# Scan layer: the state's last column copied by ScalarE, spreads ahead of loads, B loads released earlier; in the quantized MLP one ReLU block of three on ScalarE

**Trace summary.** One profiled execution on the slowest core, in us unless ns is written; L12 is line 12 of the kernel. 1 busy time (PEld: TensorE's weight loads), 2 busy tenths in 40 slices (PEclk: granted clock), 3 DMA queues, 4 the chain that ended last, 5 costly groups with the idle time before them and its releaser, 6 DMA issues. The chain is left out here.

```text
span 9843.2 us, 158806 instructions
## 1 busy us (share of the span) xinstructions
PE 7560.3 (77%) x38534; PEld 4012.6 (41%) x38534; DVE 7685.6 (78%) x10627; ACT 5994.3 (61%) x9862; POOL 6224.4 (63%) x5957
## 2 busy tenths in 40 slices
PE   7999999999565777777777777777777777777665
PEld 5777777777342232332323233232222223222244
DVE  4555555564895888888888888888888888888898
ACT  3544444444564666666666666666666666666465
POOL 0111111110784888888888888888888888888787
PEclk9999999999766888888888888888888888888666
DMA  2120221210322444444444444444444444444322
GB/s 40 33 39 14 38 39 27 38 26 13 92 93 76 130 126 134 124 137 129 130 134 126 135 124 136 131 128 135 127 135 125 134 133 127 136 125 133 97 92 89
DMA packets 759906, 979.87 MB, mean 100 GB/s; under 512 B 295737, under 2 KB 394810, under 8 KB 759450
## 3 DMA queue, kind: packets, MB, share of 16 engines
q1 hardware_dynamic: 759450, 975.39, 35.2%
HBM read 664.61 MB, written 109.05 MB: 79 GB/s over the span
## 5 line engine op out<-in xcount | busy, mean ns | idle before, releaser
L1285 DVE TENSOR_TENSOR_SCAN mamba_state<-mamba_ps,mamba_carry,mamba_inflow 128x512 f32<-128x512 f32 x3072 | 3732.2, 1265 | 170.1 <-ACT mamba_ps L1425 166.5
L1576 POOL TENSOR_TENSOR mamba_state<-mamba_state,mamba_c_all 128x1536 f32<-128x1536 f32 x1024 | 3522.9, 3440 | 188.2 <-POOL mamba_carry L1571 188.2
L1425 ACT ACTIVATE mamba_ps<-mamba_spread,mamba_a_neg 128x512 f32 (+1 forms) x3072 | 1976.4, 682 | 841.9 <-DVE mamba_state L1285 724.3
L1665 PE MATMUL mamba_ps<-mamba_state,mamba_fold 128*64 128x512 f32 x6144 | 1676.4, 645 | 87.2 <-POOL mamba_state L1576 87.2
L482 POOL COPY conv_staged<-conv_wide 64x240 f32 x640 | 285.3, 446 | 2109.9 <-PE conv_ps L506 1712.1
L1555 POOL TENSOR_TENSOR mamba_inflow<-mamba_spread,mamba_b_all 128x512 f32<-128x512 f32 x1024 | 1301.9, 1271 | 197.2 <-DMA mamba_spread<-mamba_raw 197.2
L1269 DVE TENSOR_TENSOR mamba_inflow<-mamba_spread,mamba_ps 128x1024 f32<-128x1024 f32 x1024 | 1250.3, 1221 | 156.7 <-DVE mamba_state L1285 50.0
L1619 PE MATMUL mamba_ps<-mamba_u_t,mamba_w_taps 96*64 96x512 f32 x2304 | 873.8, 719 | 364.2 <-ACT mamba_u_t L1361 213.1
L408 ACT ACTIVATE conv_slope<-conv_ps,conv_coef 128x500 f32<-128x500 f32 x960 | 730.2, 767 | 574.1 <-PE conv_ps L515 527.4
L283 DVE TENSOR_TENSOR conv_poly<-conv_ps,conv_slope 128x500 f32<-128x500 f32 x960 | 647.4, 678 | 537.2 <-ACT conv_slope L408 535.4
L1665 PEld LDWEIGHTS mamba_ps<-mamba_state,mamba_fold 128*64 128x64 f32 x6144 | 488.2, 145 | 1169.2 <-issue 918.4
(11 more groups left out here) (127 smaller groups left out, 10941.0 us busy)
## 6 DMA issues: line engine op xcount, KB each, us to landing
mamba_b_all<-bc_rows SPq DMA_DIRECT2D x2048, 128.0 KB, 2.8
mamba_c_all<-bc_rows SPq DMA_DIRECT2D x2048, 128.0 KB, 2.9
mamba_spread<-mamba_raw SPq DMA_DIRECT2D x768, 256.0 KB, 4.0
mlp_tok<-x SPq DMA_DIRECT2D x256, 192.0 KB, 2.4
conv_raw<-in_x SPq DMA_DIRECT2D x16, 1536.0 KB, 16.0
conv_image<-in_x SPq DMA_DIRECT2D x32, 768.0 KB, 9.0
x<-conv_image SPq DMA_DIRECT2D x32, 768.0 KB, 7.4
x<-mlp_tok SPq DMA_DIRECT2D x128, 192.0 KB, 1.9
```

What stands on the lines that cost most here:

```text
L1285: v.tensor_tensor_scan(state[:, i % STATES, j, :], ps[:, DECAY_BANK + j, :], inflow[:, i % 2, j, :], start, ALU.mult, ALU.add).then_inc(st ...
L1425: ins = s_.activation(ps[:, DECAY_BANK + j, :], spread_of(n, i % 2, 0)[:, j, :], ACT.Exp, scale=a_neg[:, j, i // 2:i // 2 + 1])
L1576: g_.tensor_tensor(state[:, i % STATES, :, :], state[:, i % STATES, :, :], c_all[:, i % C_SLOTS, :].unsqueeze(1).to_broadcast([128, JB, T] ...
L1665: ins = t.matmul(ps[64 * b:64 * b + 64, j, :], fold[:], state[:, (pair * 2 + b) % STATES, j, :], start=False, stop=pair == N // 2 - 1)
```

**Timings so far.**

| what | value |
|---|---|
| time, median of 3 runs | 9825.99 us (9824.95 to 9838.23) |
| profiled execution: time, span | 9845.37 us, 9843.2 us |
| busy share of the span: PE, DVE, ACT, POOL | 77%, 78%, 61%, 63% |
| 3300 to 9050 us (scan): DVE, ACT, POOL busy of 5750.00 us | 4993.15, 3912.01, 4741.32 us |
| 9250 to 9843 us (second MLP): DVE, ACT, POOL, PE busy of 593.00 us | 511.78, 339.01, 455.22, 361.43 us |
| a scan step on DVE: one block's scan (three a step), inflow | 1265 ns, 1221 ns |
| a scan step on POOL: carry copy, product with C, inflow | 194 ns, 3440 ns, 1271 ns |
| a scan step on ACT: one block's decay (three a step), copy of B | 682 ns, 593 ns |

**Reference program.**

```python
# the scan, for every token t in order, per channel d and state n (16 states, 192 channels)
delta = softplus(dt @ W_dt.T + b_dt)
dA  = exp(delta[..., None] * A)
dBu = delta[..., None] * Bm[:, :, None, :] * xc[..., None]
h = dA_t * h + dBu_t
y = einsum('bdn,bn->bd', h, C_t)
...
# the MLP; q_mul rounds to e5m2, q_acc to float16
y = q_acc(einsum('bsk,nk->bsn', q_mul(x), q_mul(W)))
y = q_acc(y + q_mul(b))
h = relu(qlinear(x, W1, b1)); y = qlinear(h, W2, b2)
```

**Modification.** In the scan, GpSimd's copy of the states' last column becomes a ScalarE copy placed behind the decays of the next step; GpSimd waits for it before it multiplies the states by C. `to_back` of block 0 moves from step 9 to step 8. SyncE issues the spreads of a step in front of that step's waits and loads; a load of B waits until the row that it overwrites has been read by ScalarE and GpSimd, where it waited for a product with C; the next tokens load at step 9, where it was step 15. In the MLP, the third block's bias and ReLU goes from VectorE to ScalarE, and the result gets a buffer of four slots of its own, so a slot of tokens is loaded again once the result is computed, without a wait for its store.

```diff
# MLP, SyncE
-                sp.dma_start(out_g[...], tok[:, s, :, :]).then_inc(stored[s % 2], 16)
+                sp.dma_start(out_g[...], result[:, s % R_SLOTS, :, :]).then_inc(stored[s % R_SLOTS], 16)
...
                 store(q, k)
-                sp.wait_ge(stored[(k - 1) % 2], (q * (U // 2) + (k + 1) // 2) * 16)
-                load(q, k + U - 1)
+                load(q, k + U)
# MLP, VectorE
-                for j in range(HB):
-                    own.mark(v.tensor_scalar(r_16[:, j, :], h_16[:, s % 2, j, :], b1_q[:, j:j + 1], 0.0, ALU.add, ALU.max))
+                for j in range(HB - 1):
+                    own.mark(v.tensor_scalar(r_16[:, s % 2, j, :], h_16[:, s % 2, j, :], b1_q[:, j:j + 1], 0.0, ALU.add, ALU.max))
                 own.wait()
                 dve.wait_ge(o16_ready, g + 1)
+                dve.wait_ge(r16_ready, g + 1)
# MLP, ScalarE: called last in a step, behind to_o16
+            def relu(q, k):
+                g, j = q * U + k, HB - 1
+                act.wait_ge(h16_ready, (g + 1) * HB)
+                s_.activation(r_16[:, k % 2, j, :], h_16[:, k % 2, j, :], ACT.Relu, bias=b1_q[:, j:j + 1]
+                              ).then_inc(r16_ready, 1)
# MLP, GpSimd
+                pool.wait_ge(stored[s % R_SLOTS], (q * (U // R_SLOTS) + k // R_SLOTS + 1) * 16)
+                settle(pool)
                 pool.wait_ge(y16_ready, g + 1 + SEED)
-                nc.gpsimd.tensor_tensor(tok[:, s, :, :], tok[:, s, :, :], y_16[:, s % 2, :, :],
+                nc.gpsimd.tensor_tensor(result[:, s % R_SLOTS, :, :], tok[:, s, :, :], y_16[:, s % 2, :, :],
                                         ALU.add).then_inc(result_ready, 1)
# scan, SyncE, in step i of chunk n
+                    if i in (10, 11, 12) and not last:
+                        spread_out(n + 1, i - 10)
+                    if ahead < N or not last:
+                        sp.wait_ge(inflow_2_ready, n * N + i + 2)
+                        settle(sp)
+                        sp.wait_ge(b_copied, n * N + i + 2)
+                        settle(sp)
+                        if ahead < N:
+                            load_b(n, ahead)
+                        else:
+                            load_b(n + 1, ahead - N)
                     if i < N - C_SLOTS or not last:
                         sp.wait_ge(part_ready, n * N + i + 1)
...
-                    if i < N - C_SLOTS - 1:
-                        load_b(n, i + C_SLOTS + 1)
-                    elif not last:
-                        load_b(n + 1, i + C_SLOTS + 1 - N)
...
-                    if i in (10, 11, 12) and not last:
-                        spread_out(n + 1, i - 10)
# scan, ScalarE, in step i of chunk n: called right behind decay_of
+            def save_carry(n, i):
+                act.wait_ge(state_ready, (n * N + i + 1) * JB)
+                settle(act)
+                s_.copy(carry[:, 1, i, :], state[:, i % STATES, :, T - 1]).then_inc(carry_saved, 1)
...
                         if i == 8:
+                            to_back(n + 1, BLOCK_0, 1)
                             to_e(n + 1, BLOCKS_1_2, 2)
                         if i == 9:
-                            to_back(n + 1, BLOCK_0, 1)
                             to_back(n + 1, BLOCKS_1_2, 2)
# scan, GpSimd, in front of the product with C
-                    pool.wait_ge(state_ready, (u + 1) * JB)
-                    g_.tensor_tensor(carry[:, 1, i, :], state[:, i % STATES, :, T - 1], ones[:],
-                                     ALU.mult).then_inc(carry_saved, 1)
                     pool.wait_ge(carry_saved, u + 1)
```

More of the change, by code:

```diff
@@ L624, in quantized_mlp @@
     U = 8
+    R_SLOTS = 4
     SEED = 2
@@ L638, in quantized_mlp @@
         tok = sb("tok", [128, U, PER, C])
+        result = sb("result", [128, R_SLOTS, PER, C])
         normed = sb("normed", [128, 2, PER, C])
@@ L650, in quantized_mlp @@
         h_16 = sb("h_16", [128, 2, HB, GROUP], F16)
-        r_16 = sb("r_16", [128, HB, GROUP], F16)
+        r_16 = sb("r_16", [128, 2, HB, GROUP], F16)
         h_q = sb("h_q", [128, 2, HB, GROUP], E5M2)
@@ L670, in quantized_mlp @@
         loaded = [sem(f"tokens{s}_loaded") for s in range(U)]
-        stored = [sem("even_stored"), sem("odd_stored")]
+        stored = [sem(f"result{s}_stored") for s in range(R_SLOTS)]
         stats_ready = sem("stats_ready")
@@ L680, in quantized_mlp @@
         h16_ready = sem("h16_ready")
+        r16_ready = sem("r16_ready")
         hq_ready = sem("hq_ready")
@@ L685, in quantized_mlp @@
         result_ready = sem("result_ready")
+        settled = sem("settled")
         dve_own = sem("dve_own")
@@ L698, in over_steps, with settle @@
                 step(0, g, g)
+        def settle(eng):
+            eng.sem_inc(settled, 1)
         def has(g, lag):
@@ L717, in store @@
                 sp.wait_ge(result_ready, g + 1 + SEED)
-                sp.dma_start(out_g[bass.ds(g, 1)].rearrange("g p i c -> (g p) i c"), tok[:, s, :, :]).then_inc(stored[s % 2], 16)
+                sp.dma_start(out_g[bass.ds(g, 1)].rearrange("g p i c -> (g p) i c"), result[:, s % R_SLOTS, :, :]
+                             ).then_inc(stored[s % R_SLOTS], 16)
             def before():
@@ L726, in body @@
                 store(q, k)
-                sp.wait_ge(stored[(k - 1) % 2], (q * (U // 2) + (k + 1) // 2) * 16)
-                load(q, k + U - 1)
+                load(q, k + U)
+            for s in range(R_SLOTS):
+                sp.sem_inc(stored[s], 16)
             before()
-            store(0, 0)
             last = GROUPS - U
@@ L734, in _ @@
             with sp.Fori(0, turns) as q:
-                for k in range(1, U + 1):
+                for k in range(U):
                     body(q, k)
-            for k in range(1, 1 + last % U):
-                body(turns, k)
-            for g in range(last + 1, GROUPS):
+            for g in range(last, GROUPS):
                 store(0, g)
-            for s in range(2):
-                sp.wait_ge(stored[s], GROUPS // 2 * 16)
+            for s in range(R_SLOTS):
+                sp.wait_ge(stored[s], (GROUPS // R_SLOTS + 1) * 16)
         @block.vector
@@ L782, in relu @@
                 dve.wait_ge(hq_ready, g + SEED)
-                for j in range(HB):
-                    own.mark(v.tensor_scalar(r_16[:, j, :], h_16[:, s % 2, j, :], b1_q[:, j:j + 1], 0.0, ALU.add, ALU.max))
+                for j in range(HB - 1):
+                    own.mark(v.tensor_scalar(r_16[:, s % 2, j, :], h_16[:, s % 2, j, :], b1_q[:, j:j + 1], 0.0, ALU.add, ALU.max))
                 own.wait()
                 dve.wait_ge(o16_ready, g + 1)
-                v.tensor_copy(h_q[:, s % 2, :, :], r_16[:], saturate=False).then_inc(hq_ready, 1)
+                dve.wait_ge(r16_ready, g + 1)
+                v.tensor_copy(h_q[:, s % 2, :, :], r_16[:, s % 2, :, :], saturate=False).then_inc(hq_ready, 1)
             statistics(0, 0)
@@ L834, in to_o16 @@
                         ).then_inc(o16_ready, 1)
+            act.wait_ge(weights_ready, 3)
             act.sem_inc(o16_ready, SEED)
@@ L852, in step @@
                     to_o16(q, k - 2)
+                if has(g, 0):
+                    relu(q, k)
             over_steps(act, step)
@@ L1012, in mamba_layer @@
         carry = sb("carry", [128, 2, N, JB])
-        ones = sb("ones", [128, JB])
         ident = sb("ident", [128, 128])
@@ L1196, in body @@
                 for i in range(N):
+                    ahead = i + C_SLOTS + 1
                     if i == N - C_SLOTS - 1 and not last:
@@ L1206, in body @@
                         load_c(n + 1, i + C_SLOTS - N)
-                    if i < N - C_SLOTS - 1:
-                        load_b(n, i + C_SLOTS + 1)
-                    elif not last:
-                        load_b(n + 1, i + C_SLOTS + 1 - N)
                     if i == 5 and not last:
                         store_bc(n + 1)
-                    if i in (10, 11, 12) and not last:
-                        spread_out(n + 1, i - 10)
                     if i == 7 and not first:
                         store(n - 1)
-                    if i == 15 and not first and not (isinstance(n, int) and n + SLOTS - 1 >= COUNT):
+                    if i == 9 and not first and not (isinstance(n, int) and n + SLOTS - 1 >= COUNT):
                         sp.wait_ge(stored, n * 32)
@@ L1485, in body @@
                         decay_of(n + 1, 0)
+                    save_carry(n, i)
                     if not last:
@@ L1524, in _ @@
             g_ = nc.gpsimd
-            g_.memset(ones[:], 1.0).then_inc(newton_ready, 1)
-            pool.wait_ge(newton_ready, 1)
             def variances(m):
@@ L1534, in refine @@
                 pool.wait_ge(guess_ready, m + 1)
-                steps = m * 5 + 1
+                steps = m * 5
                 g_.tensor_tensor(newton[:], guess[:], guess[:], ALU.mult).then_inc(newton_ready, 1)
```

**Effect.** The kernel now needs 1.5% less time.

The changed kernel takes 9681.4 us (median of 4 runs, 9666.99 to 9698.88) where the kernel before takes 9827.65 (median of 4 as well): a ratio of 0.985, with a 95% interval of 0.9834 to 0.9867. It is faster by 146 us, well outside the forecast of 9200 to 9460 us around 9320. The profiled execution took 9698.88 us, with a span of 9697.0 us.

A forecast was written before the change was run, and what follows sets the result against it. VectorE was taken to set the scan's pace and to be nearly always busy in the MLP. From 9826 us, 415 for the scan (6.5 us times 64 chunks) and 90 for the MLP came off: about 9320 us, range 9200 to 9460.

The forecast's parts named there:

- With `to_back` a step earlier TensorE can start about 5 us sooner, so I expect 4.5 us a chunk back: Scan, step 10: VectorE's 5.31 us stall in `to_dx`, behind a late TensorE sum, shrinks by 4.5 us a chunk.
- issuing them earlier should return about 2 us: Scan: spreads and B rows issued earlier return about 2 us of the 2.3 us a chunk that scans wait for decays.
- neither should reach VectorE: Scan: the carry's 0.18 us a step on ScalarE falls into waits; GpSimd's product, 0.6 us later, runs two steps ahead.
- I take 0.35 us times 256 groups, 90 us.: MLP: VectorE loses a 0.44 us operation and most 0.3 us token waits; of 0.7 us a group, 0.35 is gained.
- the rival: Whole kernel: ScalarE sets the pace, its 0.18 us a step and 0.59 us a group add up, about 10160 us; slower 0.04.

**Why the prediction was wrong.**

The direction was right and the size was not: 505 us were forecast and 146 measured. The main cause is that VectorE's earlier arrival was worth nothing at step 7 of a chunk. There its scan waits for a chain of ScalarE and TensorE that prepares the next chunk. ScalarE makes `xc`, the next chunk's input after the convolution. TensorE multiplies it by the weights for dt, B and C (`project_dbc`), does sums of the present chunk, and multiplies dt by its weights (`project_v`). ScalarE reads that before it makes the decays of step 7. SyncE's new order of loads made that chain longer, because TensorE, idle longer in front of it, ran its first link at half clock. Four matmuls whose result nothing reads, put into that idle time, made the changed kernel 135.6 us faster (9545.8 against 9681.4 us).

- "With `to_back` a step earlier TensorE can start about 5 us sooner, so I expect 4.5 us a chunk back", 288 us in all. The mechanism was right: the wait of 5.16 us a chunk in step 10 is gone. The size was too large. This move alone took the kernel from 9829.0 to 9618.5 us, 210.6 us or 3.3 a chunk. `to_dx` of the next block then waits 2.19 us in step 11, because its sum can start only when block 0 has been read, and TensorE has gone idle in between. 77 us of the shortfall are here.
- "issuing them earlier should return about 2 us", of the spreads and the rows of B, 128 us in all, and a carry copy that costs nothing. This is the step that failed most: it left out the path through TensorE. The late loads were a smaller prize than it says. Of the 2.3 us a chunk that the scans waited for decays, 0.49 were already that path at step 7, and the 1.53 in step 0 fell to 0.24 with the `to_back` move alone (with the carry copy on ScalarE and the old order of loads it was 1.21). What the new order took away was a wait that the prediction did not name, 1.94 us in front of step 5 for TensorE's `project_out`. With it VectorE was done with step 6 sooner, 8.95 us behind the end of `xc` where it was 10.91. But the path from there through `project_dbc`, the sums and `project_v` already ended last at step 7, so this gain only became a wait. What was paid on top is the clock: TensorE's idle time before `project_dbc` went from 1.7 to 3.9 us, its granted clock there from 1.00 to 0.50, its matmuls from 2.79 to 5.40 us, and the path from 12.74 to 15.71 us. The 0.49 us from before, the 1.96 by which VectorE is earlier and the 2.97 by which the path is longer add up to 5.42. VectorE now waits 5.41 there, about as much as `to_back` had saved in step 10. With the clock kept up by the unread matmuls the wait fell to 2.32 us, and the scan to 5872.9 us from its first to its last step. With the `to_back` move alone it took 5887.8. So the loads and the carry together bring 15 us with the unread matmuls beside them, and lose 123 as they are (6011.3 against 5887.8).
- "neither should reach VectorE", of the carry copy. Beside SyncE's new order of loads that nearly held: the copy put back on GpSimd gave 9658.7 us, an interval that overlaps the change's. Beside the old order it did not: there the copy on ScalarE made the scan 111.8 us longer. GpSimd's product with C waits for the copy, and the loads of the old order wait for the product, which would explain it, but no run isolated this path.
- "I take 0.35 us times 256 groups, 90 us." The MLPs gained 56 us (26.9 and 28.8). The waits for tokens went, 29.2 us in 93 groups. The block of ReLU did not pay: VectorE's remaining two take 1418 ns a group and the three had taken 1326. One takes 333 ns at the least and 1071 at the most. Of the 512 after the change, 321 took over 600 ns, where it was 134 of 768 before. Each of the 321 ended 146 to 153 ns behind the end of a GpSimd operation that ended while it was under way, as an operation does that stood waiting for GpSimd; of the 191 shorter ones 6 ended as close behind one. The Trainium skill, "SBUF — State Buffer", section "Who interferes with whom", says that VectorE in its two-port modes and GpSimd exclude each other for whole instructions, and the trace agrees. That was read from the traces and not tried apart.
- Slower, as the rival had it, with ScalarE as the pace of both stages, did not come about: the MLPs still gained, and in the scan ScalarE itself stood waiting, in 2000 us for VectorE's scans 210.1 us in front of the decays and for TensorE's `project_v` 131.5.

What stays open is how the loads and the carry copy act together. SyncE's old order put back alone gave 9668.7 us and the copy put back on GpSimd alone 9658.7, both about the time of the change, while the kernel that has neither in the scan would be 119 us faster than the change (an estimate: 9618.5 less the MLPs' 56 is 9562.5). The waits show that each removes a wait and brings another, not why these weigh the same.

**What to carry to other kernels.**

A wait that is taken away is only worth the distance to the next thing that ends last: follow the preparation chain through all of its engines before you add up the savings of the engine that waits for it. When an engine is done earlier with one piece of work but the operand of the next is not there earlier, it idles longer, and on TensorE that idle time had a price of its own here. An engine can also be given too little to do: try a few matmuls that nobody reads, sized to end before the operand arrives. Four brought 135.6 us here; eight held the next link up and left the wait at step 7 where it was.

**What the runs showed of the hardware.**

TensorE's clock was not in the sum, and keeping it up was worth 135.6 us, nearly as much as the whole change. In front of `project_dbc` 1.7 us of idle time left the granted clock at 1.00 (2.4 GHz), and 3.9 us were followed by 0.50 (1.2 GHz), with matmuls of 635 ns on average against 1064. The changed kernel with the gap filled has them at 601 ns again. The kernel before shows it within itself: in the last two chunks TensorE was idle for 4.5 and 3.9 us there, and the matmuls took 1072 and 1044 ns. The Trainium skill, "TensorE: Matmul & The Clock Gate", section "HAM oscillation — how this bites in real kernels", describes bursts of matmuls that each start at the low clock because of the wait between them; the trace agrees: in each of the 64 chunks of the changed kernel these matmuls took 881 ns or more on average, against 601 at the full clock.

ScalarE took 746 ns for the ReLU block of 128x512 with its bias, from 16-bit to 16-bit in SBUF, against 590 for a plain copy of the same size from PSUM; the forecast had priced it by the second. No run shows which of the differences makes it longer.
